# The writes of a tile's slots to the slot table: eight in a row instead of one per TensorE block

### What is the reference?

```python
x = x + cross_attention(layernorm(x), ctx, ctx, mask, ...)
x = x + linear_attention(layernorm(x), ...)

h = layernorm(x).reshape(-1, 512)                # the mixture of experts
shared = silu(h @ shared_wg.T) * (h @ shared_wu.T) @ shared_wd.T
topw, topi = top_k(sigmoid(h @ gate_w.T), 8)
topw = topw / topw.sum(-1, keepdims=True)
pos = ...                                        # place of each (row, choice) within its expert
buf[topi, pos] = h                               # rows gathered by expert
out_buf = expert_ffn(buf)                        # silu(g) * u, then down
routed = (out_buf[topi, pos] * topw[..., None]).sum(1)
x = x + shared + routed
```

### What does the change do?

The waits between the writes go away. In the middle tiles the eight writes follow one another from step 8 on, once the tile's slots are ready; for the last tile but one all eight follow its step "pos". Writes, their order and their data stay the same.

```diff
-PACE = ("v", "A3", "DEN1", "NUM1")
-PACED = K - 1 - len(PACE)
...
                 if front and s == WRITE:
                     table_ready(t - 2)
                 if front and WRITE <= s < WRITE + K:
-                    wait(pool, s_kv, 6 * (BT * t + b) + k, tick)
                     write(s - WRITE)
...
                 if n == "outproj":
-                    if type(t) is int and t == NT - 1:
-                        px_wait(pool, n, t)
-                        write(K - 1)
                     root(norm_post(t, 1))
                     root(norm_post(t, 2))
                 if n == "pos" and type(t) is int and t >= NT - 2:
                     table_ready(t)
-                    for j in range(EARLY if t == NT - 1 else PACED):
+                    for j in range(EARLY if t == NT - 1 else K):
                         write(j)
-                if n in PACE and type(t) is int and t == NT - 1:
-                    px_wait(pool, n, t)
-                    write(PACED + PACE.index(n))
```

### What does the profiler show before the change?

The page is one execution under the profiler, slowest core; times in us unless marked ns, Lnnn a source line. Parts: engine busy times, 40 slices in busy tenths (PEclk is TensorE's granted clock), DMA queues, the critical chain, the costliest instruction groups (busy, mean ns, idle before and its releaser), DMA issues. The chain is left out here.

```text
span 1289.4 us, 31822 instructions
## 1 busy us (share of the span) xinstructions
PE 1225.0 (95%) x9830; PEld 923.9 (72%) x9831; DVE 733.9 (57%) x1509; ACT 594.8 (46%) x1184; POOL 395.2 (31%) x312
## 2 busy tenths in 40 slices
PE   5999999999999999999999789999999999999993
PEld 4887788787887887877786347766777676667661
DVE  4445665756656657566557746556555556655550
ACT  2453433433434434333342165566655656656551
POOL 0002012021021120210202324566554656756442
PEclk9999999999999999999999999999999999999997
DMA  6732110210201102101012277999999999999886
GB/s 223 288 117 45 51 37 19 69 36 12 76 19 50 38 19 69 36 19 58 13 50 68 74 264 252 314 314 342 302 297 283 308 330 333 347 283 317 260 236 106
DMA packets 67370, 205.44 MB, mean 159 GB/s; under 512 B 16064, under 2 KB 18496, under 8 KB 56913
## 3 DMA queue, kind: packets, MB, share of 16 engines
q1 hardware_dynamic: 43392, 159.78, 34.3%
q0 software_dynamic: 23888, 44.40, 16.5%
HBM read 177.32 MB, written 37.03 MB: 166 GB/s over the span
## 5 line engine op out<-in xcount | busy, mean ns | idle before, releaser
L982 PE MATMUL bank<-ch,wkh 128*128 128x256 f32 x512 | 157.2, 307 | 11.9 <-DVE cl L660 8.4
L566 ACT ACTIVATE kt<-bank,colb 128x256 f32<-128x256 f32 x128 | 60.7, 474 | 225.7 <-PE bank L984 225.7
L459 POOL TENSOR_TENSOR rstd<-vep,half 128x1 f32<-128x1 f32 x32 | 20.7, 647 | 462.2 <-DVE vep L641 462.2
L1650 PE MATMUL ebank<-guh,xth 128*128 128x512 f32 x380 | 154.8, 407 | 1.5 <-DVE xtl L1548 0.8
L1543 DVE TENSOR_TENSOR gul<-wgu,guh 128x2048 fp32r<-128x2048 f32 x54 | 123.8, 2293 | 56.9 <-ACT guh L1459 56.8
L1387 POOL DMA_INDIRECT xg<-xn_rows,ig x95 | 123.4, 1299 | 89.8 <-issue 64.7
L1652 PE MATMUL ebank<-guh,xtl 128*128 128x512 f32 x380 | 149.0, 392 | 0.0
L1651 PE MATMUL ebank<-gul,xth 128*128 128x512 f32 x380 | 148.3, 390 | 0.0
L983 PE MATMUL bank<-cl,wkh 128*128 128x256 f32 x512 | 145.0, 283 | 0.0
L984 PE MATMUL bank<-ch,wkl 128*128 128x256 f32 x512 | 144.9, 283 | 0.0
L1680 PE MATMUL ebank<-wd,ht 128*128 128x512 f32 x292 | 134.3, 593 | 0.8 <-ACT ht L1444 0.8
(11 more groups left out here) (242 smaller groups left out, 2466.5 us busy)
## 6 DMA issues: line engine op xcount, KB each, us to landing
wgu<-in_egu SPq DMA_DIRECT2D x54, 1024.0 KB, 8.7
wd<-in_edn SPq DMA_DIRECT2D x54, 512.0 KB, 6.5
sgu<-in_egu SPq DMA_DIRECT2D x17, 1024.0 KB, 9.0
craw<-in_ctx SPq DMA_DIRECT2D x32, 514.0 KB, 3.3
sdn<-in_edn SPq DMA_DIRECT2D x17, 512.0 KB, 5.7
wqkv<-in_wqkv SPq DMA_DIRECT2D x1, 3072.0 KB, 18.1
second_sums<-x1b SPq DMA_DIRECT2D x9, 256.0 KB, 3.9
xa<-in_x SPq DMA_DIRECT2D x8, 256.0 KB, 3.0
```

The source lines that it names most:

```text
L982: mm(out, wkh[:, c, w], h[:, c, :], start=c == 0, stop=False)
L1650: mm(out, ah[:, c, :], bh[:, c, :], start=c == 0, stop=False)
```

### What were the times without the change?

| | |
|---|---|
| time, median of 3 runs | 1292.07 us (1289.84 to 1292.19) |
| profiled execution: its time, its span | 1291.37 us, 1289.4 us |
| TensorE (PE) busy | 1225.0 us, 95% of the span |
| VectorE (DVE) busy | 733.9 us, 57% |
| ScalarE (ACT) busy | 594.8 us, 46% |
| GpSimd (POOL) busy | 395.2 us, 31% |
| slot table writes (L469) | 64, in all 62.3 us, 974 ns each |
| first and last of them start | at 193.0 and 741.7 us |
| mean granted TensorE clock | 0.991 |

### Faster or slower?

New time over old: 0.9968, so close to no change.

The changed kernel takes 1287.01 us (median, 1286.5 to 1288.79) against 1291.92 us for the kernel before in all its runs beside it: ratio 0.9968, 95% interval 0.9957 to 0.9979.

What follows compares the result with a forecast made beforehand. The prediction took TensorE to bound the attention stage and the removed GpSimd waits to be off the path. Its terms summed to 0 us, give or take a few tenths: forecast 1291.8 us, range 1289.9 to 1293.6 us.

Steps and rivals of the forecast that it cites:

- TensorE sets the time in the attention stage: Up to about 745 us, TensorE was taken as the limit, busy 10.95 of 11.00 us during a tile's first writes.
- The change removes only waits on GpSimd, which is off the path: Attention stage: only GpSimd waits go, nothing follows sooner, so 0 us on the path, give or take a few tenths.
- The largest total wait for VectorE is 2.2 us: Over 190 to 760 us, TensorE's largest total wait for VectorE was read as 2.2 us in five waits.
- the two stretches of the tile: TensorE busy 10.95 of 11.00 us while first writes go out, and 57.90 of 59.00 us after the last write.
- The burst: A middle tile's eight unpaced writes at 1.26 us each: about 10.1 us, from 364.6 to about 374.7 us.
- idleness: GpSimd's idle time before the rstd at 412.07 us, which waits for VectorE: from 21.42 us to some 37 us.
- the tail: One write leaves its place ahead of the last tile's first rstd; GpSimd already idled 0.85 us there, so no gain.
- Writes back to back hold up VectorE where TensorE waits for it: Score reads and last tile's chain: estimated 0.5 us in each of eight tiles, giving 1296 us; slower by over 0.2%: 0.08.

### Why was the prediction wrong?

The main cause: before the change, one of a tile's eight indirect writes to the slot table was issued just when TensorE ran the 64 small matmuls of attention times values, and these took 1.29 us in place of 0.78 us in five passes over a tile (0.96 us in a sixth). Together that is 2.73 us, and the attention stage got shorter by 2.75 us (500.81 to 498.06 us between the same two points); the spans of the two profiled executions differ by 2.5 us, the medians by 4.9 us (1291.92 to 1287.01 us). With that one write alone moved forward, and all other pacing kept, the kernel took 1288.3 us against 1291.03 us (ratio 0.9976); with that one write alone held at its old place in the changed kernel, it took 1291.31 us (0.9998).

- "TensorE sets the time in the attention stage" was right, and it is why the gain counts in full: TensorE has no slack there, so what shortens its own instructions shortens the kernel.
- "The change removes only waits on GpSimd, which is off the path" was the step that failed. The waits are off the path, but they also chose the moment of each write, and the write itself acts on TensorE. The forecast asked what a write can delay among GpSimd's successors and on VectorE, and never what it does to TensorE's matmuls.
- "The largest total wait for VectorE is 2.2 us" is a right reading and was no evidence: a group of matmuls that is slowed while it runs is not a wait in the profile. That wait is 2.3 us after, and TensorE's busy sums of the two stretches of the tile that the forecast read are the same to 0.05 us as well. Neither stretch holds the write that mattered: they end at 375 us and begin at 391 us, and it starts at 379.89 us.
- The burst takes 9.9 us (forecast 10.1) and is followed by 37.05 us of idleness (forecast 37); the tail gained nothing, as forecast: from the last tile's residual addition to the last write there are 49.41 us before and 49.44 us after.
- "Writes back to back hold up VectorE where TensorE waits for it", the way to slower, did not come: TensorE's wait for the scores went from 2.2 to 2.3 us in all. The changed kernel's burst runs instead while TensorE does 64 matmuls with 128 columns of weights and 128 columns streamed, which last 7.31 us before and after, with one write meeting them before (at 369.07 us) and five after:

```profile
368.55 7.31 PE L1091 MATMUL bank<-xt,wqkv 128*128 128x128 f32 x64
```

```profile
367.92 7.31 PE L1082 MATMUL bank<-xt,wqkv 128*128 128x128 f32 x64
```

The profile before had it in plain view, in TensorE's order of time: the same 64 matmuls last 1.29 us at 379.67 us and 0.78 us at 422.01 us. A list by groups does not show it, because the duration of each single instruction is the same, in a view of this one group before and after:

```profile
L1032 PE MATMUL bank<-att,vb x64: 196/196/217, 379.7 to 380.8; 128*32 128x32 f32 x64
```

```profile
L1023 PE MATMUL bank<-att,vb x64: 196/196/217, 379.0 to 379.6; 128*32 128x32 f32 x64
```

Each has its 196 ns (shortest, median and longest are the three numbers), but the last one starts 1.1 us after the first before and 0.6 us after the first now: the instructions are started further apart. Slices of 0.1 us of the group before (PE, then its weight loads, with their counts) show where:

```profile
379.70:379.80 0.10, 0.10 (x14) 0.10 (x16) 1.00 0.00 0
379.80:379.90 0.10, 0.10 (x21) 0.10 (x18) 1.00 0.00 0
379.90:380.00 0.10, 0.10 (x19) 0.05 (x6) 1.00 0.00 0
380.00:380.10 0.10, 0.09 (x10) 0.04 (x3) 1.00 0.00 0
380.10:380.20 0.10, 0.10 (x12) 0.10 (x13) 1.00 0.00 0
380.20:380.30 0.10, 0.10 (x19) 0.10 (x16) 1.00 0.00 0
380.30:380.40 0.10, 0.10 (x17) 0.07 (x7) 1.00 0.00 0
380.40:380.50 0.10, 0.08 (x8) 0.00 (x0) 1.00 0.00 0
380.50:380.60 0.10, 0.07 (x5) 0.07 (x7) 1.00 0.00 0
380.60:380.70 0.10, 0.10 (x16) 0.10 (x19) 1.00 0.00 0
```

Weight loads drop from 18 in a slice to 6 and 3 just after the write starts at 379.89 us, come back to 13 and 16, drop again, to none some 0.5 us into it, and are back at 19 while it still runs (to 380.85 us). The clock is at its full 2.4 GHz level throughout (1.00), so it is not the clock.

It is the issue of the write, not its data: the DMA engines moved no packet from 379.6 to 381.0 us, and the write's packets come after 381.4 us, when the group is over. Nor is it the loading of instructions: a packet of them (0.02 MB) falls into this group in the second and the fourth pass, before and after the change, and into none of the others, and the group lasts 1.29 us before and 0.78 us after in all of the first five passes. The Trainium skill (Perfetto Trace Analysis, DMA Instruction — SWDGE (GPSIMD)) says that the profiled window of such an instruction is the making of descriptors and not the movement of data; this trace agrees: the window ends at 380.85 us, ahead of the packets. That any GpSimd work at this moment would do it is excluded: an addition of 1.27 us on GpSimd in the same place left the 64 matmuls at 0.78 us. So is the wait ahead of the write: put alone at that place, with the eight writes in their burst, it left them at 0.78 us as well. No other kind of transfer was tried there.

What stays open is what the two share. The Trainium skill (SBUF — State Buffer, SBUF: two separate sides) says that only GpSimd and VectorE contend among the engines and that TensorE never waits on anyone there. That is said of the engines' ports to SBUF, the memory on the chip; TensorE as a whole does slow down, from 0.78 to 1.29 us for this group, while GpSimd issues a write. Whether it is that memory against the page, the way by which instructions reach the engine, or another part, no run here tells. One reading adds to it: VectorE's first read of the scores, which waits for the score matmuls just ahead of the group, is late too. Before and after:

```profile
380.24 1.42 DVE L747 TENSOR_TENSOR prob<-bank,cap 128x257 f32<-128x257 f32 x4 [2.60 <-PE bank L1022]
```

```profile
379.38 1.42 DVE L738 TENSOR_TENSOR prob<-bank,cap 128x257 f32<-128x257 f32 x4 [2.37 <-PE bank L1013]
```

It starts 1.21 us after the score matmuls began (379.03 us) before the change and 0.98 us after (378.40 us) now, and so in all five passes, to 0.01 us; with the write held at its old place in the changed kernel it is 1.21 us again. So the write delays more than the 64 matmuls: the end of those ahead of them, the signal of it, or the start of VectorE itself; which, the trace does not tell.

Nor is it settled whether the medians fell by more than the traces explain: 4.9 us as they stand and 4.1 us by the ratio, against 2.75 us in the attention stage, with an interval of the ratio from 2.7 to 5.6 us that holds both 4.1 and 2.75. The other kernels without the collision gained 0.24% (that write alone moved), 0.34% (the burst, and the wait alone at the old place) and 0.22% (the same with the addition), and from the last tile's residual addition to the end the six profiled executions scatter between 596.65 and 598.33 us with and without the collision.

### What carries over to other kernels?

Where one engine is saturated, compare the elapsed time of the same group of its instructions at each of its places in order of time; a place that is longer than its sisters shows neither in the waits nor in the mean of one instruction. A transfer off the path was not free at every moment here: look at what the saturated engine does while one is issued, and try moving its issue away from stretches of many tiny instructions. A wait that paces one engine by another ties the two events together, so such a collision comes back in every pass.

### What did the runs show of the hardware that was not expected?

An indirect write issued by GpSimd (0.96 us, 128 entries of 8 bytes) stretched 64 matmuls of 32 columns that ran at the same time from 0.78 to 1.29 us, and VectorE's read of the scores ahead of them began 0.23 us later; five of these writes in the course of 64 matmuls of 128 columns left those at 7.31 us, and a GpSimd addition of 1.27 us left the small ones at 0.78 us. Undisturbed, a tiny one takes 0.012 us of the engine (0.78 / 64) and a large one 0.114 us (7.31 / 64).
